# Graph layer with edge gathers: one supertile in twelve fed from an on-chip table, products on row and column tiles

**Profiler page.** How to read it: one execution, slowest core, us unless ns; L and a number is a source line. 1 busy time by engine, 2 the same in 40 slices (tenths; PEclk the granted TensorE clock), 3 DMA queues, 4 the chain that set the end, 5 groups by cost and what they waited for, 6 DMA issues and landing times.

```text
span 2059.2 us, 27377 instructions
## 1 busy us (share of the span) xinstructions
PE 1724.6 (84%) x7894; PEld 1135.5 (55%) x7894; DVE 690.8 (34%) x1389; ACT 313.0 (15%) x462; POOL 1530.9 (74%) x1619
## 2 busy tenths in 40 slices
PE   6887898788878898788888888889888888887986
PEld 4555565455555565455555555556555555554654
DVE  3533333333333333333333333343333333334432
ACT  1111111111111211111111111121111111112211
POOL 5777777777777777777777777777777777777774
PEclk7988878988889788988889888888888889889886
DMA  7232222223232332323223232233223223232321
GB/s 272 73 84 73 83 75 83 83 73 84 73 83 76 97 84 73 83 74 84 80 76 84 74 83 73 84 95 84 83 73 85 74 83 83 74 84 75 103 76 48
DMA packets 86200, 174.10 MB, mean 85 GB/s; under 512 B 42838, under 2 KB 43996, under 8 KB 86044
## 3 DMA queue, kind: packets, MB, share of 16 engines
q0 software_dynamic: 51584, 105.75, 20.3%
q1 hardware_dynamic: 33292, 64.73, 9.3%
q10 hardware_dynamic: 1296, 3.28, 0.4%
HBM read 167.21 MB, written 6.42 MB: 84 GB/s over the span
## 4 chain that ended last, share of the span: by engine, by line
POOL 57%; issue 22%; PE 16%; DVE 2%; POOLq 1%; DMA 1%; ACT 1%; DVEq 0%; ACTq 0%; SPq 0%
POOL hl_src L345 57%; PE w_ps L452 4%; PE agg_ps L473 4%; PE h_ps L461 4%; PE w_ps L450 1%; PE node_ps L514 1%; DVE stats L649 1%; DMA hl_src<-hl_table,idx_sb 1%; POOLq L354 0%; DVE hl_y L644 0%; ACT hl_y L407 0%; PE w_ps L439 0%; POOLq L357 0%; PE node_ps L452 0%; DVE msg_sb L622 0%
## 5 line engine op out<-in xcount | busy, mean ns | idle before, releaser
L345 POOL DMA_INDIRECT hl_src<-hl_table,idx_sb x1612 | 1525.0, 946 | 506.5 <-issue 489.5
L473 PE MATMUL agg_ps<-onehot,msg_sb 128*128 128x128 f32 x3224 | 538.6, 321 | 295.5 <-issue 237.9
L622 DVE TENSOR_TENSOR msg_sb<-w_ps,hl_src 128x512 f32<-128x512 f32 x403 | 278.5, 691 | 1190.5 <-DMA hl_src<-hl_table,idx_sb 1084.1
L473 PEld LDWEIGHTS agg_ps<-onehot,msg_sb 128*128 128x128 f32 x3224 | 485.7, 231 | 332.6 <-issue 315.7
L461 PE MATMUL h_ps<-rbf_sb,We_sb 64*128 64x512 f32 x806 | 535.8, 749 | 15.4 <-DVE split_rows L576 12.8
L452 PE MATMUL w_ps<-We_sb,h_sb 128*128 128x128 f32 x3224 | 547.3, 321 | 0.0
L390 ACT ACTIVATE h_sb<-h_ps,be_sb 128x512 f32<-128x512 f32 x403 | 276.9, 687 | 1658.2 <-PE h_ps L461 1658.1
L452 PEld LDWEIGHTS w_ps<-We_sb,h_sb 128*128 128x128 f32 x3224 | 461.5, 221 | 109.7 <-issue 109.7
L591 DVE TENSOR_TENSOR onehot<-const_ps,rel 128x512 f32<-128x512 f32 x403 | 274.4, 681 | 14.1 <-issue 13.9
L450 PEld LDWEIGHTS w_ps<-split_rows,ones 3*128 3x128 bf16 x403 | 37.3, 93 | 369.4 <-issue 369.4
L461 PEld LDWEIGHTS h_ps<-rbf_sb,We_sb 64*128 64x128 f32 x806 | 137.0, 212 | 74.6 <-issue 32.0
(11 more groups left out here) (52 smaller groups left out, 86.7 us busy)
## 6 DMA issues: line engine op xcount, KB each, us to landing
rbf_sb<-in_rbfT SPq DMA_DIRECT2D x101, 512.0 KB, 3.6
hl_src<-hl_table,idx_sb POOLq DMA_INDIRECT x1612, 2.5
xT_h2T<-in_xT SPq DMA_DIRECT2D x7, 448.0 KB, 6.0
x_sb<-in_x_rows SPq DMA_DIRECT2D x1, 3136.0 KB, 12.5
hl_table<-hl_y SPq DMA_DIRECT2D x12, 256.0 KB, 2.8
out<-hl_y ACTq DMA_DIRECT2D x4, 512.0 KB, 3.1
idx_sb<-in_srcT SPq DMA_DIRECT2D x101, 8.0 KB
dst_i<-in_dstT SPq DMA_DIRECT2D x1, 806.0 KB, 5.3
```

What stands on the lines that cost most here:

```text
L345: pool.indirect_dma_start(hl_src[:, out_slot, t * H:(t + 1) * H], None, hl_table[:, :], bass.IndirectOffsetOnAxis(ap=slot_tile, axis=0)).t ...
L473: last = pe.matmul(ps, msg_sb[:, place, t * H:(t + 1) * H], onehot[:, place, t * WIN:(t + 1) * WIN], start=(t == 0), stop=(t == TILES - 1))
L622: dve.tensor_tensor(msg_sb[:, place, :], w_ps[place][:, :], hl_src[:, j, :], ALU.mult).then_inc(msg_ready, 1)
```

**Starting point.**

| what | value |
|---|---|
| median of 3 runs | 2062.13 us (2061.09 to 2064.44) |
| profiled execution, span | 2059.2 us |
| PE (TensorE) busy | 1724.6 us, 84% |
| DVE (VectorE) busy | 690.8 us, 34% |
| ACT (ScalarE) busy | 313.0 us, 15% |
| POOL (GpSimd) busy | 1530.9 us, 74% |
| DMA | 174.10 MB, mean 85 GB/s |

**Reference program.**

```python
w = silu(rbf @ We1 + be1) @ We2 + be2          # rbf: one row of 64 per edge
m = w * (h[src] @ Wlin)                        # h = x
agg = segment_sum(m, dst, num_segments=6250)
out = silu(agg @ Wn1 + bn1) @ Wn2 + bn2
result = layernorm(x + (h + out))
```

**Patch.** The loop body has twelve supertiles, not eight, and `hl_src` six places, not eight. The twelfth supertile of each body has no gathers. Its 512 source indices are loaded to all partitions (`src_bc`); for each of the 49 blocks of nodes, VectorE compares them with the node number of every partition (`hot_ring`, 513 columns), and TensorE multiplies the on-chip table by that one-hot matrix, once with the table rounded to float32r (`hl_hi`) and once with the remainder (`hl_lo`), all 98 products adding into one PSUM bank. ScalarE copies the bank, TensorE turns it, ScalarE puts it into `hl_src`. The 49 blocks are spread over ten steps of the body.

The first products are issued in pairs, each on 64 rows of the array, into two banks. The one-hot matrix of the window is 32 nodes wide; it is now the stationary operand, and each of the four tiles has 32 columns of the array of its own. ScalarE copies the result, and one product with `fold` adds the four parts. The bias product has its three rows padded with zeros to 128. `x_rows` is loaded over `hl_y`, and the node parts use `h1_ps` in place of banks of their own.

```diff
-BODY = 8
-WIN = 128
+BODY = 12
+SLOTS = 6
+WIN = 32
+PICK = BODY - 1
+PICK_TILES = 4
+RING = 7
+BATCHES = 10
...
+        def fetched(it, j):
+            return TILES - PICK_TILES if j == PICK and not (isinstance(it, int) and it == LOOPS) else TILES
...
 # GpSimd
+                if not fetched(it, j):
+                    return
...
-                for t in range(TILES):
+                for t in range(TILES - fetched(it, j), TILES):
                     col = (j % CHUNK) * TILES + t
-                    gather(idx_sb[:, slot, col:col + 1], j, t, gathered[j])
+                    gather(idx_sb[:, slot, col:col + 1], j % SLOTS, t, gathered[j % SLOTS])
...
 # ScalarE
+            act.activation(hl_hi[:, :], hl_y[:, :], ACT.Copy).then_inc(hi_ready, 1)
...
+            def step(it, j):
+                n = nth(it, j)
+                if j == PICK and picking(it):
+                    act.wait_ge(pick_turned, it + 1)
+                    act.wait_ge(msg_ready, n - SLOTS + 1)
+                    act.activation(hl_src[:, j % SLOTS, 0:PICK_COLS], pick_ps[:, 0:PICK_COLS],
+                                   ACT.Copy).then_inc(pick_placed, 1)
+                if to_come(it, j) > 2:
+                    silu(it, j + 2)
+                if j == BATCHES and picking(it):
+                    act.wait_ge(hot_used, it * NBLK + NBLK)
+                    act.activation(pick_sb[:, :], pick_ps[:, 0:PICK_COLS], ACT.Copy).then_inc(pick_copied, 1)
+                act.wait_ge(part_ready, n + 1)
+                if not at_first(it, j, 2):
+                    act.wait_ge(agg_ready, n - 1)
+                act.activation(part_sb[:, j % 2, :], part_ps, ACT.Copy).then_inc(part_copied, 1)
...
 # TensorE
+            def first_products(it, j, count):
+                q = j % BODY
+                if q % CHUNK == 0:
+                    pe.wait_ge(rbf_loaded[q // CHUNK], (it + j // BODY) * 16 + 16)
+                if not at_first(it, j, 2):
                     pe.wait_ge(silu_done, nth(it, j))
+                for i in range(count):
+                    pe.matmul(h1_ps[i][:, :], We1_sb[i * K:(i + 1) * K, :], rbf_of(q + i),
+                              start=True, stop=True).then_inc(h1_ready, 1)
...
+            def window_parts(it, j):
+                n, place = nth(it, j), j % 2
+                pe.wait_ge(onehot_ready, n + 1)
+                pe.wait_ge(msg_ready, n + 1)
+                if not at_first(it, j, 1):
+                    pe.wait_ge(part_copied, n)
                 for t in range(TILES):
-                    last = pe.matmul(ps, msg_sb[:, place, t * H:(t + 1) * H],
-                                     onehot[:, place, t * WIN:(t + 1) * WIN], start=(t == 0), stop=(t == TILES - 1))
+                    last = pe.matmul(part_ps[t * WIN:(t + 1) * WIN, :],
+                                     onehot[:, place, t * WIN:(t + 1) * WIN],
+                                     msg_sb[:, place, t * H:(t + 1) * H], start=True, stop=True)
+                last.then_inc(part_ready, 1)
+
+            def window_sum(n, place):
+                pe.wait_ge(part_copied, n + 1)
+                if not (isinstance(n, int) and n < 1):
+                    pe.wait_ge(added, n)
+                pe.matmul(agg_ps, part_sb[:, place, :], fold[:, :], start=True, stop=True)\
+                  .then_inc(agg_ready, 1)
+
+            def pick_blocks(it, batch):
+                if batch == 0:
+                    if at_first(it, 0, 1):
+                        pe.wait_ge(split_done, 1)
+                    else:
+                        pe.wait_ge(pick_placed, it)
+                for b in BATCH[batch]:
+                    hot = hot_ring[:, b % RING, 0:PICK_COLS]
+                    pe.wait_ge(hot_ready, it * NBLK + b + 1)
+                    pe.matmul(pick_ps[:, 0:PICK_COLS], hl_hi[:, b * H:(b + 1) * H], hot,
+                              start=(b == 0), stop=False)
+                    pe.matmul(pick_ps[:, 0:PICK_COLS], hl_lo[:, b * H:(b + 1) * H], hot,
+                              start=False, stop=(b == NBLK - 1)).then_inc(hot_used, 1)
+
+            def pick_turn(it):
+                pe.wait_ge(pick_copied, it + 1)
+                cols = pick_sb[:, :].rearrange("h (e g) -> h e g", g=PICK_TILES)
+                for t in range(PICK_TILES):
+                    last = pe.transpose(pick_ps[:, t * H:(t + 1) * H], cols[:, :, t], ident[:, :])
+                last.then_inc(pick_turned, 1)
...
             def step(it, j):
+                left_over = to_come(it, j)
+                if j % 2 == 0 and left_over > 2:
+                    first_products(it, j + 2, min(2, left_over - 2))
+                if left_over > 1:
                     second_product(it, j + 1)
-                window_sum(it, j)
+                if picking(it) and 1 <= j <= BATCHES:
+                    pick_blocks(it, j - 1)
+                if not at_first(it, j, 1):
+                    window_sum(nth(it, j) - 1, 1 - j % 2)
+                elif j == 0:
+                    pe.wait_ge(fold_ready, 1)
+                window_parts(it, j)
+                if picking(it) and j == BATCHES:
+                    pick_turn(it)
...
             def part(n, g0, g1, supertiles):
                 if supertiles:
                     pe.wait_ge(added, supertiles)
+                    pe.wait_ge(silu_done, supertiles + 3)
...
+                if supertiles:
+                    pe.wait_ge(y_ready, g1)
...
 # VectorE
+            dve.tensor_tensor(hl_lo[:, :], hl_y[:, :], hl_hi[:, :], ALU.subtract).then_inc(split_done, 1)
...
+            def pick_hots(it, batch):
+                if batch == 0:
+                    dve.wait_ge(src_loaded, it * 32 + 32)
+                for b in BATCH[batch]:
+                    if not at_first(it, b, RING):
+                        dve.wait_ge(hot_used, (it * NBLK + b) - (RING - 1))
+                    dve.tensor_scalar(hot_ring[:, b % RING, :], src_bc[:, :, 0:PICK_ROW], node_id[:, b:b + 1], None,
+                                      ALU.is_equal).then_inc(hot_ready, 1)
+
             def step(it, j):
                 n, place = nth(it, j), j % 2
                 if not at_first(it, j, 2):
-                    dve.wait_ge(agg_ready, n - 1)
-                make_onehot(place, rel[:, bass.ds(n * TILES, TILES)], onehot_ready)
+                    dve.wait_ge(part_ready, n - 1)
+                make_onehot(onehot[:, place, :], WIN, rel[:, bass.ds(n * TILES, TILES)], onehot_ready)
 
                 dve.wait_ge(w_ready, n + 1)
-                dve.wait_ge(gathered[j], turn(it, j, BODY) * 16 * TILES)
-                dve.tensor_tensor(msg_sb[:, place, :], w_ps[place][:, :], hl_src[:, j, :],
+                if fetched(it, j):
+                    dve.wait_ge(gathered[j % SLOTS], landed(it, j))
+                if picking(it) and j == PICK:
+                    dve.wait_ge(pick_placed, it + 1)
+                dve.tensor_tensor(msg_sb[:, place, :], w_ps[place][:, :], hl_src[:, j % SLOTS, :],
                                   ALU.mult).then_inc(msg_ready, 1)
                 if not at_first(it, j, 1):
-                    add_window(n - 1, 1 - place)
+                    add_window(n - 1)
+                if picking(it) and j < BATCHES:
+                    pick_hots(it, j)
```

More of the change, by code:

```diff
@@ L30 @@
 CHUNK = 4
-BODY = 8
-WIN = 128
+BODY = 12
+SLOTS = 6
+WIN = 32
+WIDE = 128
 ROWS = 4
@@ L40 @@
 F32 = mybir.dt.float32
+F32R = mybir.dt.float32r
 BF16 = mybir.dt.bfloat16
@@ L54, in build_gnn_layer @@
     TAIL = NSUP - LOOPS * BODY
+    CHUNKS = BODY // CHUNK
     NGRP = -(-NBLK // ROWS)
     GROUPS = [(g * ROWS, min(NBLK, (g + 1) * ROWS)) for g in range(NGRP)]
-    AGG_COLS = NPAD - 1 + WIN
+    AGG_COLS = NPAD - 1 + WIDE
     FAR = float(1 << 20)
-    NWIN = -(-NPAD // WIN)
+    NWIN = -(-NPAD // WIDE)
     PARTS, done_groups = [], 0
-    for it in (LOOPS // 3, 2 * LOOPS // 3, LOOPS - 4):
-        passed = (it * BODY + SPLIT_AT) * NPAD // NSUP - WIN
+    for it in (LOOPS // 3, 2 * LOOPS // 3, LOOPS - 3):
+        passed = (it * BODY + SPLIT_AT) * NPAD // NSUP - WIDE
         groups = max(done_groups, passed // (ROWS * P))
@@ L69, in build_gnn_layer @@
     assert all(g1 > g0 for _, g0, g1 in PARTS) and done_groups < NGRP
-    assert K * 2 == P and LOOPS >= 2 and TAIL < CHUNK and BODY == 2 * CHUNK
+    assert K * 2 == P and LOOPS >= 2 and BODY == CHUNKS * CHUNK and BODY % SLOTS == 0
+    assert WIN * TILES == P and BODY % 2 == 0 and SLOTS % 2 == 0
+    PICK_COLS = PICK_TILES * P
+    PICK_ROW = -(-PICK_COLS // 3)
+    PICK_PAD = 3 * PICK_ROW
+    PER_BATCH = [NBLK // BATCHES + (i < NBLK % BATCHES) for i in range(BATCHES)]
+    BATCH = [range(sum(PER_BATCH[:i]), sum(PER_BATCH[:i + 1])) for i in range(BATCHES)]
+    assert BATCHES <= BODY - 2
     WEIGHT_LOADS = 7
+    H2T_GROUPS = max([g1 - g0 for _, g0, g1 in PARTS] + [LAST_PART[1] - LAST_PART[0]])
     hl_table = nc.dram_tensor("hl_table", (NPAD, H), F32, kind="Internal").ap()
```

(143 more changed lines are left out.)

90 lines of the change are left out of this document (43 added, 47 removed).

**Outcome.** New time over old: 0.934, so faster.

| | before | after |
|---|---|---|
| median | 2061.78 us | 1926.19 us (1925.38 to 1926.98) |
| ratio, 95% interval | 1 | 0.934 [0.9329, 0.9352] |
| profiled span | 2059.2 us | 1925.2 us |
| first gather issued, last gather issued | 22.11, 2037.19 us | 30.69, 1898.50 us |
| from the last issue to the end | 22.0 us | 26.7 us |

Faster by 136 us. From the page of the kernel after, the busy line, the clock in 40 slices, the chain and the costliest groups; they answer to the earlier trace rows.

What follows compares the result with a forecast made beforehand. The prediction took GpSimd's gather issue as the bound: 2062 us less 164 us for 132 dropped gathers is 1898 us, plus 35 us for the start and node parts. It forecast 1932 us, range 1892 to 2020.

Steps and rivals of the forecast that it cites:

- the dropped gathers: GpSimd's gathers in the loop: 132 of 1612 go at 1.244 us each, saving 164 us if GpSimd stays the bound.
- That TensorE fits into GpSimd's time: Loop body of twelve supertiles: TensorE's products and transposes sum to 56 us, as much as GpSimd has (54.7 us).
- a one-hot product of 512 columns: TensorE, table times one-hot matrix: an estimated 0.25 us each, 98 per body, 24.5 us.
- a pair of first products on two halves of the rows: TensorE, loop body: if the two halves of the array overlap, first products take 6 x 1.12 = 6.7 us.
- That TensorE runs at its higher clock: TensorE in the loop: times such as 1.12 us per first product were used, with no clock level stated.
- VectorE's part: VectorE per body: 49 one-hots, 29 us, plus products and sums, 14 us: 43 us, mostly in ten of twelve steps.
- one-hot compare: VectorE, loop body: about 0.6 us for each of 49, beside 0.68 us for the 512-wide compare.
- That GpSimd stays the bound, plus an allowance: Whole kernel: GpSimd still paces the loop, 2062 - 164 = 1898 us, and 35 us are added for little slack.
- What was given back: Start and node parts: 35 us added to 1898 us because three nearly full engines leave little slack.
- the splitting of the table: At the start: about 8 us on each of two engines, by 0.69 us per 512 columns, finding little slack.
- The node parts: Three early ones find little slack beside nearly full engines; covered by the 35 us added, with no size of their own.
- The way to a slower kernel, one-hot products at 0.38 us: TensorE in the loop: 69 us per body, 33 bodies about 2360 us; chance of a slower kernel 0.12.

**Why the prediction was right in its time, and where its reasons missed.**

The main cause is the dropped gathers. GpSimd paced the kernel before, at 1.25 us for each of 1612 indirect gathers, and the change takes out 132 of them, 165 us. With all gathers issued and no one-hot products, but the tiles and the rest of the change kept, the kernel took 2080.23 us, 18 us more than before; with the gathers dropped, 1926.19 us, ratio 0.934 [0.9329, 0.9352]. The prediction named this step and its size (164 us), and its total of 1932 us (its terms give 1933) lies 6 us from the measured time. Step by step:

- **That TensorE fits into GpSimd's time: right, and by little.** It was estimated at 56 us per body of twelve supertiles, against 54.7 us for GpSimd's 44 gathers, so by these figures it did not quite fit, and the sum went on with GpSimd's all the same. In the trace a body takes 53.8 to 53.9 us, with TensorE busy 98% of a stretch of 100 us. The terms: a one-hot product of 512 columns 0.234 us from start to start, 0.25 estimated; a pair of first products on two halves of the rows 1.13 us, as long as one alone before (1.12), as estimated. The second product took 1.05 us, 1.16 before. The Trainium skill, "TensorE: Matmul & The Clock Gate", section "Part 3: Packing small matmuls — row/col tiling", says that matmuls on different tiles of the array can run at the same time; this trace agrees (1.13 us for two). With the pairs taken apart the kernel took 2029.14 us: the overlap carries 103 of the 136 us, though the tiles by themselves gain nothing.
- **That TensorE runs at its higher clock: assumed without a reason.** Every TensorE term came from rows at the higher level. In the kernel before there are also supertiles at the lower one, where a first product takes 2.07 us and not 1.12, and a supertile 6.26 us (409.54 to 415.80):

```profile
409.54 2.07 PE L461 MATMUL h_ps<-rbf_sb,We_sb 64*128 64x512 f32 x2
...
412.08 2.08 PE L452 MATMUL w_ps<-We_sb,h_sb 128*128 128x128 f32 x8
...
415.80 2.07 PE L461 MATMUL h_ps<-rbf_sb,We_sb 64*128 64x512 f32 x2
```

  After the change the granted clock was 1.00 from 1000 to 1100 us, 0.80 before. That it rose was not argued, and here the prediction was lucky.
- **VectorE's part: one-hot compare undersized.** 0.60 us was said, less than the 0.68 of the row it was taken from, without a reason; five take 3.37 us, 0.67 each. That makes 33 us per body, not 29, and VectorE was busy 83% of that stretch of 100 us. It mattered, since two kinds of step alternate in the body: those without first products take 4.70 us, paced by these compares, and those with a pair of them 5.11 us, paced by TensorE.
- **That GpSimd stays the bound, plus an allowance: missed.** The sum took GpSimd's time and added 35 us for the splitting of the table and the node parts; it foresaw three engines nearly full, but not that two of them would wait for each other in turn. After the change it is TensorE and VectorE, each waiting for the other, that set the end: with 132 further gathers left out in one run the kernel took 1918.35 us, 8 us less, where GpSimd's time would have fallen by 165 us. With half of the one-hot products left out it took 1917.65 us (0.9302 [0.9287, 0.9318]), and there GpSimd set the pace again, at 54.95 us per body. Relieving either side brings less than half a per cent, so the two bounds nearly coincide, and that is why the sum by the wrong one came out close: in part luck.
- **What was given back: right in size (30 us for 35), wrong in part.** The prediction did not see the store of the index rows, 4,224 small packets, which holds up the loads behind it: the first edge product came at 48.82 us, 30.62 before. With the rows stored one body at a time it came at 34.13 us and the kernel took 1914.97 us (0.9288 [0.9272, 0.9303]): 11 us of the loss is this store. The Trainium skill, "DMA: Bandwidth & Descriptors", section "Issuing engines are not separate DMA queues", says that DMAs of all engines run on the same 16 DMA engines and interleave; the trace agrees: a store on ScalarE's queue delayed loads on SyncE's, a 0.5 KB bias vector landing 17.8 us after its issue, and 4.6 us with most of the store issued later. The node parts were seen: the three bodies that hold one last 65.6 to 69.6 us, 12 to 16 more than the others, and against GpSimd's pace a body regains only about 1 us, 54.9 less 53.9. A fourth stop was not seen: VectorE's counts of edges that do not fit their windows, behind the first body, make the next copy into `hl_src` come after 64.4 us, some 10 late. The splitting was said to take 8 us on each of two engines and took 5.43 us on ScalarE and 6.69 us on VectorE. How much of the remaining 19 us is the splitting, how much the parts and how much the counts was not measured apart.
- **The way to a slower kernel, one-hot products at 0.38 us: not so.** 0.38 us is the length of one record, from its start to its end, and the next product starts before that end. The one-hot products' records are as long, 0.39 to 0.40 us, but start 0.234 us apart at a granted clock of 1.00, and it is this distance that adds up.

**What to carry to other kernels.**

When work moves off the pacing engine, add up every other engine in the same unit (here a body of twelve supertiles), from the distance between the starts of rows that run back to back, not from their lengths, and look for engines that wait for each other in turn: their pace is that of the slower one in each step, above the busy time of either. A bound that is nearly caught up with makes all that was hidden behind it count at once: a start that is 15 us later, a stop at a node part, a store of small packets. A wait that is removed in one place can turn up behind the next DMA; the time, not the row, tells whether it is gone.

**What the runs showed of the hardware.**

- **float32r products.** A product of 128x512 in float32r runs at 0.234 us from start to start, at a granted clock of 1.00. The float32 second product, 4 x 128 columns, takes 0.89 us where it runs straight behind the bias product, about four times as long for as many columns.
- **The granted clock.** In the stretch from 1000 to 1100 us it was 0.80 before (TensorE busy 88 us of 100), 1.00 after the change (98 us) and 0.74 with the tiles alone (65 us). The busy share alone does not set this order: with half of the one-hot products left out TensorE was busy 84 us, less than before, at 0.97. The eight records of a second product took 1.05 us after the change, and 1.91 us with the tiles alone, where TensorE had idled 1.75 us shortly before: the levels of 2.4 and 1.2 GHz.
- **VectorE holds up gathers.** GpSimd's two slow issues at the start, 3.59 and 6.42 us in place of 0.94, overlap two VectorE instructions with both inputs in SBUF, 1.82 us (from 46.95) and 6.69 us (from 48.80); with most of the store of the index rows issued later, both pairs came some 14 us earlier together. In the kernel before, one issue took 2.88 us around the same 1.82 us instruction. The 1617 one-hot compares, with one input tensor in SBUF, left the gathers at 0.95 us. The Trainium skill, "SBUF — State Buffer", section "Who interferes with whom", says that a VectorE instruction with two SBUF inputs contends with a GpSimd instruction that reads SBUF; the trace agrees. It was not tried apart.
